# A graph layer and a mixture-attention layer on eight cores: final steps rewritten, row sums turned before they are inverted, ones rows written by ScalarE, orders replanned

### What does this kernel compute?

```python
def gnn(node_features, adj, weight, bias):                   # adj 2048 x 2048, 128 features
    neighbours = adj @ node_features
    edges = jnp.einsum('ij,ji->i', adj, adj)[:, None]
    return jnp.concatenate((node_features, neighbours, edges), axis=1) @ weight + bias

def ffn(x, ...):                                             # 4 heads, 4 experts, d = 32
    sx = jnp.einsum('bsh,ndh->bnsd', x, hl_w) + hl_b[None, :, None, :]
    pad = sx == 0
    q, k, v = ...                                            # q for each expert
    att = softmax(q @ k * d ** 0.5 + causal)
    qkv = jnp.where(pad[:, :, None], 0.0, att @ v)
    out = jnp.transpose(qkv, (0, 1, 3, 2, 4)).reshape(b, nh, s, ne * d)
    gs = softmax(jnp.einsum('bnsf,nef->bnse', out, gate_w) + gate_b[None, :, None, :], axis=-1)
    mixed = jnp.einsum('bnsed,bnse->bnsd', out.reshape(b, nh, s, ne, d), gs)
    resid = sx[jnp.arange(nh), jnp.arange(nh)]
    fx = layernorm(mixed + resid, ln_g, ln_b)                # per head, over d
    pm = fx == 0
    hx = relu(jnp.where(pm, 0.0, fx @ fc1_w.T + fc1_b))
    hx = jnp.where(pm, 0.0, hx @ fc2_w.T + fc2_b)
    hx = layernorm(hx + fx, fnorm_g, fnorm_b)
    fout = hx.reshape(b, s, h)
    fg = softmax(fout @ fgate_w.T, axis=-1)
    return (fout.reshape(b, s, nh, d) * fg[..., None]).reshape(b, s, h)

x = x + gnn(layernorm(x), adj, ...)
x = x + ffn(layernorm(x)[None], ...)[0]
```

### Which lines change?

- Gate and row sums: the weighted values are masked ("weigh", before "heads") and go to the gate products ("logits"), while the row sums are copied, turned per token ("sum_turn") and inverted. In the last group the row sums have a bank of their own (M0), and the two no longer wait for each other. The kept mask, the residual's turn and the gate bias (added by a product into the same bank, as a fifth part) are steps ahead of it.
- Sum over experts by two adds; the square of the first norm on VectorE; the variance scaled beside ScalarE's logarithm, which takes the scale itself.
- Second norm: "centre" is the block diagonal of I - 1/32. The products `back_x` and `back` give the centred rows; `back_y` and `back_g` give the rows times `fnorm_g` and, in 16 columns more, the output gate's parts per head. The output logits are these parts times the reciprocal deviations, summed, plus a bias part. The turn of the normalised rows, its copy and the product with `fgate` are gone.
- ScalarE's exponential sums its output; the last product and add are one instruction.
- The ones rows of the keys are written by ScalarE, before by GpSimd.
- `RANKS`, `REACH` and the planner's constants are new, so the order of instructions on every engine is new.

```diff
     for h in range(NH):
-        add(("key_ones", h), "POOL", 1.9, [("key_ones", h - 1)] if h else [], shared=True)
+        add(("key_ones", h), "ACT", 1.9, [("key_ones", h - 1)] if h else [])
...
-        add(("heads", g), "DVE", 0.67, [("sums", t // 2)])
-        add(("row_sums", g), "ACT", 0.4, [("heads", g)], free=("pv", min(i // 2 for i, x in enumerate(TILES) if x[0] == g)))
+        first = min(i // 2 for i, x in enumerate(TILES) if x[0] == g)
+        add(("kept", g), "DVE", 0.22, [("sxT", g)], shared=True)
+        apart = g == NG - 1
+        after = [("pv", t // 2), ("kept", g)] + ([] if apart else [("sums", t // 2)])
+        add(("weigh", g), "DVE", 0.45, after, free=("pv", first) if apart else None)
+        add(("row_sums", g), "ACT", 0.4, [("sums", t // 2)] + ([] if apart else [("weigh", g)]), free=None if apart else ("pv", first))
...
-ISSUE, LANDING, FLYING = 0.47, 2.0, 10
+ISSUE, LANDING, FLYING, SLOW, SLOW_UNTIL = 0.47, 2.3, 12, 1.2, 24.0
...
+                if kind == "key_ones":
+                    h = name[1]
+                    act.activation(keys[KR:KR + 4, h, :].rearrange("r (b c) -> r b c", c=P),
+                                   ones[KR:KR + 4, :].unsqueeze(1).to_broadcast([4, NT, P]), ACT.Copy).then_inc(s["key_ones"], 1)
...
-                        link(dve.reduce_sum(t["mixed"][:].rearrange("p n d -> p (n d)"),
-                                            t["shared"][:].rearrange("p e n d -> p (n d) e"), AX))
+                        link(dve.tensor_tensor(pair[:], shared[:, 0:2], shared[:, 2:4], ALU.add))
+                        link(dve.tensor_tensor(t["centred"][:], pair[:, 0], pair[:, 1], ALU.add))
...
-                        link(act.activation(t["ln_var"][:, k, :], t["var"][:, k, :], ACT.Ln, bias=eps[:, 1:2]))
+                        link(act.activation(t["ln_var"][:, k, :], t["sum"][:, k, :], ACT.Ln, bias=eps[:, 1:2], scale=1.0 / D))
...
+                    elif kind == "hidden":
+                        link(dve.tensor_scalar(t["hidden"][:], bank_of("fc1", f)[:, 0:P], w["fc1_b"], 0.0, ALU.add, ALU.max))
+                        dve.tensor_tensor(t["hidden_m"][:], t["hidden"][:], t["nonzero"][:], ALU.mult).then_inc(s["hidden"], 1)
...
-                        link(dve.scalar_tensor_tensor(out=t["fc_m"][:], in0=bank_of("fc2", f)[:, 0:P], scalar=w["fc2_b"],
-                                                      in1=t["nonzero"][:], op0=ALU.add, op1=ALU.mult))
-                        dve.tensor_tensor(t["fc_out"][:], t["fc_m"][:], t["fxT"][:], ALU.add).then_inc(s["fc_out"], 1)
+                        dve.scalar_tensor_tensor(out=t["fc_m"][:], in0=bank_of("fc2", f)[:, 0:P], scalar=w["fc2_b"],
+                                                 in1=t["nonzero"][:], op0=ALU.add, op1=ALU.mult).then_inc(s["fc_m"], 1)
...
+                        link(dve.tensor_tensor(t["out_part"][:], parts, spread(t["rstd"][:, 1, :], NH), ALU.mult))
+                        link(dve.reduce_sum(t["out_logit"][:], t["out_part"][:].rearrange("p n j -> p j n"), AX))
+                        dve.tensor_reduce(t["out_max"][:], t["out_logit"][:], AX, ALU.max, negate=True).then_inc(s["out_max"], 1)
...
+                        act.activation(t["out_exp"][:], t["out_logit"][:], ACT.Exp, bias=t["out_max"][:], accum_out=t["out_sum"][:]
+                                       ).then_inc(s["out_exp"], 1)
...
+                    elif kind == "back_x":
+                        pe.matmul(bank[:, 0:P], t["fxT"][:], w["centre"], start=True, stop=False, skip_group_check=True
+                                  ).then_inc(s["back_x"], 1)
+                    elif kind == "back_y":
+                        pe.matmul(bank[:, 0:BACK], t["fxT"][:], back_w, start=True, stop=False, skip_group_check=True)
+                        pe.matmul(bank[:, BACK:BACK + NH], w["fnorm_b_col"].to_broadcast([P, P]), w["fgate"], start=False, stop=True,
+                                  skip_group_check=True).then_inc(s["back_y"], 1)
                     elif kind == "back":
-                        pe.transpose(bank[:, 0:P], t["fc_out"][:], ident[:]).then_inc(s["back"], 1)
+                        pe.matmul(bank_of("back_x", f)[:, 0:P], t["fc_m"][:], w["centre"], start=False, stop=True,
+                                  skip_group_check=True).then_inc(s["back"], 1)
                     else:
+                        pe.matmul(bank_of("back_y", f)[:, 0:BACK], t["fc_m"][:], back_w, start=False, stop=True,
+                                  skip_group_check=True).then_inc(s["back_g"], 1)
```

More of the change, by code:

```diff
@@ L83 @@
 RANKS = {
[L84 to L89, removed]
@@ new lines @@
+    "stats1": (-65.44, -181.42, -145.12, 506.85), "rstd": (599.08, 0.34, -177.57, -161.12),
+    "refine": (-200.3, -47.87, -41.25, 77.4), "xn": (-241.1, -127.75, -146.58, -38.34),
+    "xn_b": (21.14, 27.02, -207.75, -134.11), "bias": (-184.75, 567.9, -306.04, -124.37),
+    "turn": (-181.49, -720.24, 235.45, -34.99), "xnT": (-132.59, 130.31, -10.67, 136.36),
+    "zero": (47.65, -179.4, -112.31, 526.14), "cols": (313.8, 23.07, -770.14, -183.26),
+    "edge_sum": (-18.69, -113.81, 254.23, 693.88), "nbr": (-77.18, 36.55, 536.73, 31.26),
@@ new lines @@
+    "pv": (830.56, 422.93, 493.11, -92.62), "add_pair": (13.32, -51.38, 11.27, 67.39),
+    "sums": (555.04, -13.22, -16.05, 55.46), "row_sums": (-596.64, -188.42, -5.33, 194.8),
+    "sum_turn": (4.58, -157.34, -422.04, -205.05), "logits": (-16.11, -63.74, 39.77, 167.76),
+    "mix_turn": (-167.88, -107.52, -760.26, 141.87), "gate_shift": (-34.0, -71.16, -190.71, -114.56),
+    "gate_exp": (554.85, 47.33, -57.39, 615.66), "shared": (24.16, 72.47, -44.52, 79.28),
[3 rows of a table added]
+    "fxT": (153.26, -584.88, -764.41, -47.64), "nonzero": (228.07, 22.28, 144.09, 465.31),
[4 rows of a table added]
@@ L284, in tasks @@
[L284 to L287, removed]
+        last = max(i for i, x in enumerate(TILES) if x[0] == HG * f + HG - 1)
+        line("resid", "PE", (2 * P, 0.2), ("sxT", HG * f + HG - 1), ("pv", last // 2), claim="ANY")
+        line("logits", "PE", (256, 0.4), ("weigh", HG * f + HG - 1), ("resid", f))
+        line("sum_turn", "PE", (256, 0.4), ("row_sums", HG * f + HG - 1), ("resid", f))
@@ L301, in tasks @@
[L301 to L308, removed]
+        line("hidden", "DVE", 0.6 if f else 1.5, ("fc1", f), ("nonzero", f), free=("fc1", f))
@@ new lines, in tasks @@
+        line("sum2", "DVE", 0.27, ("square2", f), shared=True)
+        line("var2", "DVE", 0.2, ("sum2", f), shared=True)
+        line("rstd2", "ACT", 0.55, ("sum2", f))
+        line("refine2", "DVE", 0.6, ("rstd2", f), ("var2", f), shared=True)
+        line("out_max", "DVE", 0.65, ("refine2", f), ("back_g", f))
+        line("out_exp", "ACT", 0.28, ("out_max", f))
+        line("fout", "DVE", 0.6, ("out_max", f), free=("back_y", f))
+        line("result", "DVE", 0.8 if f else 3.0, ("out_exp", f), ("fout", f), ("own_back", f), shared=True)
@@ L418, in schedule @@
             if us:
-                landed = max(landed, clock[on] + LANDING) + us
+                landed = max(landed, clock[on] + LANDING) + us * (SLOW if landed < SLOW_UNTIL else 1.0)
                 landings.append(landed)
@@ L562, in spread, with sums_of, last_pair @@
             return ap.unsqueeze(2).to_broadcast([P, ap.shape[1], n])
+        def sums_of(g):
+            return banks["M0"][:, 0:EQ] if g == NG - 1 else banks["O"][:, EQ:2 * EQ]
+        def last_pair(g):
+            return max(i for i, x in enumerate(TILES) if x[0] == g) // 2
         def bank_of(*name):
@@ L619, in _ @@
             pool.memset(zeros_bf[:], 0.0).then_inc(const_steps, 1)
[L620 removed]
+            for t in fin:
+                pool.memset(t["rstd"][:, 1, :], 1.0).then_inc(const_steps, 1)
+                pool.memset(t["inv"][:, NE, :], 1.0).then_inc(const_steps, 1)
+            pool.wait_ge(const_steps, 10)
             for m in (ident_bf, ident):
@@ L972, in _ @@
                                    ACT.Exp, scale=SCALE).then_inc(s["exp"], 1)
+                elif kind == "row_sums":
+                    g = name[1]
+                    if g < NG - 1:
+                        act.wait_ge(s["weigh"], nth("weigh", g))
+                    act.wait_ge(s["sums"], nth("sums", last_pair(g)))
+                    act.activation(of_group(row_sums, g), by_tile(sums_of(g)), ACT.Copy).then_inc(s["row_sums"], 1)
                 else:
@@ L1179, in _ @@
                     t = fin[f]
-                    bank = claim(name)
-                    if kind == "logits":
-                        pe.wait_ge(s["heads"], nth("heads", HG * f + HG - 1))
-                        pe.wait_ge(s["row_sums"], nth("row_sums", HG * f + HG - 1))
-                        for e in range(NE):
-                            n, at = NH * NE, NE * NE * NH + NH * e
-                            pe.matmul(bank[:, n * e:n * e + n], heads_out[:, f, e, :], w["gate"][:, n * e:n * e + n],
```

(26 more changed lines are left out.)

312 lines of the change are left out of this document (167 added, 145 removed), and 20 rows, old and new, of the table RANKS.

### What does the profiler show before the change?

How to read it: one execution, slowest core, us unless ns; L and a number is a source line. 1 busy time by engine, 2 the same in 40 slices (tenths; PEclk the granted TensorE clock), 3 DMA queues, 4 the chain that set the end, 5 groups by cost and what they waited for, 6 DMA issues and landing times.

```text
span 228.7 us, 4004 instructions; the slowest of 8 cores (225.2 to 228.7 us)
## 1 busy us (share of the span) xinstructions
PE 208.9 (91%) x1356; PEld 116.1 (51%) x1356; DVE 152.7 (67%) x436; ACT 105.3 (46%) x232; POOL 52.6 (23%) x40
## 2 busy tenths in 40 slices
PE   6489898988998979999999999999999999999992
PEld 2145334342544437456756656756665765654440
DVE  2344654247547698986799889898975687367444
ACT  3132310012339345973893767985624678521221
POOL 8604220000000000000000421536553287720000
PEclk9979999999999999999999999999999999997999
DMA  5999999999999985940000000000000000000000
GB/s 127 258 278 327 353 306 325 302 280 323 322 271 268 304 272 160 285 158 0 3 0 0 18 3 0 3 1 3 0 3 0 3 0 4 1 4 0 11 0 11
DMA packets 12292, 28.53 MB, mean 125 GB/s; under 512 B 1392, under 2 KB 3824, under 8 KB 12272
## 3 DMA queue, kind: packets, MB, share of 16 engines
q1 hardware_dynamic: 12272, 28.27, 40.6%
HBM read 28.01 MB, written 0.26 MB: 124 GB/s over the span
## 4 chain that ended last, share of the span: by engine, by line
PE 55%; DMA 19%; DVE 12%; SPq 4%; ACT 3%; issue 3%; POOL 2%; DVEq 0%; ACTq 0%; POOLq 0%
PE bank_A L1050 13%; DMA blocks<-adj_turned 10%; DMA strips<-adj_rows 10%; PE bank_O L1165 4%; PE bank_A L1018 4%; PE bank_S L1129 3%; PE bank_O L1174 3%; PE bank_S L1150 2%; PE bank_E L1064 2%; PE bank_A L1129 2%; SPq L595 2%; POOL probs L646 2%; SPq L587 2%; PE bank_A L1150 2%; PE bank_M L1129 2%
## 5 line engine op out<-in xcount | busy, mean ns | idle before, releaser
L646 POOL TENSOR_TENSOR probs<-probs 128x1024 f32<-128x1024 f32 (+2 forms) x20 | 38.6, 1936 | 133.9 <-PE bank_O L1165 132.7
L1050 PE MATMUL bank_A<-blocks,xn 128*128 128x512 f32 x128 | 62.5, 613 | 5.2 <-DVE xn L676 3.8
L698 DVE CUSTOM_DVE_ANT_0 strips<-strips,blocks 128x512 f32<-128x512 f32 (+3 forms) x40 | 23.7, 607 | 22.5 <-DMA strips<-adj_rows 22.2
L1050 PEld LDWEIGHTS bank_A<-blocks,xn 128*128 128x128 f32 x128 | 22.8, 193 | 30.0 <-issue 24.1
L747 DVE TENSOR_REDUCE chunk_max<-bank_S 128x1 f32<-128x512 f32 (+1 forms) x35 | 22.3, 646 | 3.0 <-PE bank_S L1129 2.8
L971 ACT ACTIVATE probs<-bank_S 128x512 f32<-128x512 f32 (+3 forms) x27 | 14.0, 525 | 11.3 <-PE bank_S L1150 5.6
L1165 PE MATMUL bank_O<-probs,v_all 128*32 128x256 f32 (+3 forms) x320 | 18.6, 351 | 0.6 <-ACT probs L971 0.6
L659 DVE BATCH_NORM_STATS2 stats<-x 128x6 f32<-128x128 f32 x32 | 7.0, 281 | 14.3 <-DMA x<-x_tokens 14.2
L1129 PE MATMUL bank_S<-keys,queries 96*128 96x512 f32 (+1 forms) x35 | 16.0, 456 | 0.4 <-DVE queries L763 0.4
L971 ACT ACTIVATE probs<-bank_A 128x512 f32<-128x512 f32 (+3 forms) x24 | 12.5, 526 | 3.3 <-PE bank_A L1150 3.0
L1165 PEld LDWEIGHTS bank_O<-probs,v_all 128*32 128x32 f32 x320 | 8.9, 109 | 7.0 <-issue 3.0
(11 more groups left out here) (225 smaller groups left out, 373.5 us busy)
## 6 DMA issues: line engine op xcount, KB each, us to landing
blocks<-adj_turned SPq DMA_DIRECT2D x32, 512.0 KB, 9.9
strips<-adj_rows SPq DMA_DIRECT2D x28, 256.0 KB, 9.9
x<-x_tokens SPq DMA_DIRECT2D x4, 256.0 KB, 9.7
strips<-adj_rows SPq DMA_DIRECT2D x4, 192.0 KB, 7.7
pack<-weights SPq DMA_DIRECT2D x1, 653.5 KB, 18.0
strips<-adj_rows SPq DMA_DIRECT2D x4, 128.0 KB, 8.6
pack<-weights SPq DMA_DIRECT2D x1, 320.0 KB, 11.1
strips<-adj_rows SPq DMA_DIRECT2D x4, 64.0 KB, 8.6
```

Source lines behind the costliest of these rows:

```text
L646: pool.tensor_tensor(total, total, more, ALU.add).then_inc(s["add_pair"], 1)
L698: dve.tensor_tensor_reduce(out=strip, in0=strip, in1=blocks[:, n % BLOCK_RING, j % BLOCK_TILES, cols], scale=1.0, scalar=0.0, op0=ALU.mult ...
L1050: last = pe.matmul(bank[:], xn[:, first + j, :], blocks[:, n % BLOCK_RING, j, :], start=i == 0 and j == 0, stop=i == BLOCKS - 1 and j == B ...
```

### How long did it take before?

| | us |
|---|---|
| median of 3 runs | 230.86 (230.29 to 231.38) |
| the profiled execution | 230.47 |
| its span, slowest core (core 3) | 228.7 (cores 225.2 to 228.7) |
| PE busy | 208.9 (91%) |
| DVE busy | 152.7 (67%) |
| ACT busy | 105.3 (46%) |
| POOL busy | 52.6 (23%) |

### Did it help?

| | before | after |
|---|---|---|
| median, runs beside each other on one chip | 231.12 (230.29 to 231.82) | 233.84 (233.01 to 237.68) |
| the profiled execution | 230.47 | 233.96 |
| its span, slowest core | 228.7 | 232.2 |
| core spans | 225.2 to 228.7 | 223.7 to 232.2 |

What follows compares the result with a forecast made beforehand. Loads, then TensorE, were taken to bound the kernel up to about 200 us, then a 25 us chain of dependent steps. Its terms gave 5.0 us, with reordering about 5.5 us off 230.86: 225.3 us, range 222.3 to 229.0.

Steps and rivals of the forecast that it cites:

- the 200 us ahead of the chain: Stretch before the final chain: bound by loads, then by TensorE, busy 29.44 of 30 us in the stretch shown.
- a way to the other side: Before the final chain: replanned orders leave TensorE idle 3 to 4% more of 200 us, ending near 232.5 us; chance slower 0.06.
- The chain itself: Last 25 us, second half of the tokens: small steps each waiting for the one before, so nearly every removed step counts.
- Gate products ahead of the row sums: From 203.57 to 206.64: gate products run before row sums are complete, leaving a copy and four turns; saves 1.6 us.
- Bias add folded into the gate products, sum over experts by two adds, the square kept on VectorE and the variance scaled beside ScalarE: Second half's final chain: these cheaper small steps, including the 1.03 us sum over experts, together save 1.0 us.
- Centring by a matrix: From 219.54: add, turn, sum and subtraction, 1.4 us, become one product; saves 0.8 us.
- Output logits that come ready: From 222.98 to 225.17: 2.2 us are replaced by ready logits scaled in three steps of 0.2 us; saves 1.6 us.
- Filler products in front of the turn and the first half's last steps inside the chain: Second half's chain: turn at 216.41 starts 1.2 us after its input; a new order may win 1 us of such delays.
- its first term: Start of the final chain: gate products run before the row sums are complete; saves 1.6 us.
- The rival that the order as a whole was at fault: Whole kernel, experiments' rival: new order with added steps is worse, old order would gain; no chance given.

### Why was the prediction wrong?

The forecast was 225.3 us; the kernel took 233.8 us.

**The main cause: one wait in the queue that issues the loads.** The replanned order of SyncE put a read of the core's own rows right behind the write of the same rows, ahead of the last 12 of the adjacency loads. On the slowest core the write was issued at 75.9 us behind loads in flight and landed 8.7 us later; SyncE, the engine that issues, stood for 7.3 to 9.3 us on the eight cores. On the slowest core VectorE then stood 4.2 us for a strip, until 93.9 us, and TensorE 3.7 us behind it; after that TensorE's granted clock was 0.57 between 96 and 100 us. Four cores ended 4.6 to 7.8 us behind their neighbours. With that read moved behind the last load the changed kernel took 0.9885 of the time before instead of 1.0107, and with the read left in place but without anything to wait for 0.9891. Both ways the difference is 2.2%, about 5 us.

**The failed step** was to take the 200 us ahead of the chain as unchanged, from a stretch (120 to 150 us) in which TensorE was busy 29.44 of 30 us. That stretch stayed as full (29.76 of 30 us) and said nothing about 60 to 100 us, where the loads decide and where a new order of the issuing queue acts. The prediction itself began by saying that the loads come first, and then priced no stretch of them.

It did name a way to the other side, with a chance of 0.06: a replanned order that leaves TensorE idle for 6 to 8 us more ahead of the chain, and ends near 232.5 us. The time came out near that, the mechanism only in part. Ahead of the last add TensorE stood idle for 14.6 of 211.65 us on the slowest core, about as long as on the slowest of the kernel before (14.45 of 202.95 us). What grew was the busy time, from 188.5 to 197.1 us, at a mean granted clock of 0.97 against 0.99 and with the added products. Against its own neighbour, which ran the same program and ended at 224.4 us, the slowest core was idle for 5.4 us longer (14.6 against 9.2 us), 3.7 us of it behind the late strip, and busy for 2.5 us longer (197.1 against 194.6 us), a part of which is more time at 1.2 GHz. Busy times, slowest core and neighbour (window, length, then PE, PEld, DVE, ACT, POOL, granted clock, DMA share, GB/s):

```profile
0.00:211.65 211.65, 197.06 (x1281) 113.43 (x1282) 139.88 (x391) 108.03 (x224) 46.11 (x41) 0.97 0.44 135
```

```profile
0.00:203.83 203.83, 194.60 (x1281) 111.80 (x1282) 140.26 (x391) 108.08 (x224) 46.04 (x41) 0.97 0.46 140
```

**The chain itself, term by term.** From the end of the last pair add to the end of the span it went from 24.75 to 20.55 us on six cores, 4.2 us where about 5.5 us were forecast, and from 25.75 to 20.55 us on the two others, on which the terms below were measured.

- Gate products ahead of the row sums, 1.6 us forecast: nothing came. The prediction let them run while the row sums were still incomplete, so that only a copy and four turns would follow these. (It counted eight products and eight turns before; the code has four of each, and the trace two records for each.) From the end of the last add to the reciprocal of the sums 3.7 us passed before and 3.9 us after. The gate products no longer depend on the sums, but on TensorE they stand with the residual's turn, the bias product and four more turns ahead of the last two sets of row sums, so these began 1.3 us after the add had ended (212.94 us), and the chain goes through them. A step that isn't needed still delays when it is first in the engine's order. This is the term that was mis-sized.
- Bias add folded into the gate products, sum over experts by two adds, the square kept on VectorE and the variance scaled beside ScalarE, 1.0 us forecast: about 0.7 us. The two adds took 0.42 and 0.29 us against 1.03 us for the reduction.
- Centring by a matrix, 0.8 us forecast: 0.84 us from the feed-forward output to the centred rows.
- Output logits that come ready, 1.6 us forecast: 2.22 us became 0.62 us, 1.6 us.
- Filler products in front of the turn and the first half's last steps inside the chain, 1 us forecast: 2.1 us, since the turn now starts 0.1 us behind its input (1.2 before, on these two cores) and the first half's result no longer lies between (1.1 us). On the six other cores of the kernel before the turn already came about 0.15 us behind its input, so there this term gave 1.1 us, and that is the difference between 5.2 and 4.2 us. The prediction had read the turn from one of the two cores that had this delay.

**The balance.** On the core that ends last, the chain gave 5.2 us and 8.7 us were lost ahead of it, so its span went from 228.7 to 232.2 us. Without the wait the sum is another. The chain gives 4.2 us on most cores. With the read behind the last load, the last add ends at 202.4 us on the mean of the cores, against 202.0 us in the kernel before: 0.4 us lost by the new order and the steps added to it. (Up to the row sums of group 1, near 150 us, the new order is 1.7 us ahead; from there to the last add it loses 2.0 us.) That leaves 3.8 us, but the slowest core of the eight decides, and it gained less in the profiled execution (span 225.8 against 228.7 us, 2.9 us, with the others at 221.7 to 223.5); the ratio 0.9885 of the timed runs is 2.7 us. The wait in the queue then cost 2.2%, 5 us, on top: 1.0107, or 2.5 us slower. Without it the kernel would have taken about 228.2 us (0.9885 of 230.86), inside the range given and still 2.9 us above the 225.3 us: 1.3 us of that from the chain (its first term fell short by 1.7 us, the others together gave about 0.4 more), 0.4 us ahead of it, and a remainder of 1.2 us that lies in the scatter of the cores, since the slowest decides.

**The rival that the order as a whole was at fault falls.** With the old order kept for all common steps and only the new final steps in place, the kernel took 1.0113 of the time before, not less, and with the first half's final steps in the old places as well it took 235.4 us beside 231.7. In the first of these TensorE waited 2.3 us for the first half's turn, since VectorE's steps ahead of it met GpSimd's adds. With the turn four score products later that wait was at most 0.5 us, and the ratio 0.9985, still no gain that can be measured. In the first and the last of these three the last pair add ended 3.8 us later than before on the mean of the cores, which is about what the chain saved. The new order lost 0.4 us there once the one wait was gone.

**What stays open** is why one core of each pair took the loss. The queue stood about as long on all eight cores, but in all four pairs the core that went on later (by 1.3 to 3.2 us) was the one whose strips then landed slowly, in 6.9 to 8.3 us against 4.7 to 5.8 us; core 2 received 206 GB/s between 90 and 96 us and core 3 279 GB/s. In other timed runs it wasn't always the even core. In this one the slower core of each pair was already 0.4 to 2.9 us late near 60 us, ahead of the wait. The Trainium skill, "HBM Reference", "Specifications (TRN2)", says that the two cores of a pair share the bandwidth of their memory. That the core which goes on first takes it from its neighbour fits the order of landing, but it was only argued: no run had one core of a pair alone, and the two together moved 485 GB/s in that window and 619 GB/s between 76 and 80 us, so their sum shows no ceiling.

With the same write and read ahead of the last strips in the kernel before, the write was issued at 81.8 us with nothing of the earlier loads in flight, landed after 2.1 us, the first strip landed in 3.4 us (one core's figures), and the ratio was 1.0016 (0.9978 to 1.0054). The place of the pair alone therefore doesn't cost; which of the other conditions is needed (the loads in flight ahead of the write, how late the queue goes on, how slowly the strips land) was not separated.

### What carries over to other kernels?

When a change replans the orders, look first at the issuing queue: a transfer that waits for an earlier transfer of the same queue holds back every load behind it for as long as the earlier one takes to land through what is in flight, so such a read belongs behind the last load (another queue would be a second way, which no run here tried). The kernel before had such a wait of 3.2 to 4.4 us as well; with only blocks behind it and the strips ahead of it, TensorE stayed busy for 15.00 of the 15 us from 90 to 105 us. The share of busy TensorE in one full stretch is no bound for the stretches that loads decide; read one window for each. And a step freed of a dependence gains only if the engine's order no longer has it ahead of the step that the chain needs.

### What did the runs show of the hardware?

- A write of 32 KB landed 7.8 to 9.6 us after its issue on the eight cores of the changed kernel, with loads in flight, 4.8 to 6.0 us after it in the kernel before, and 1.7 to 3.0 us after it in the kernel before with write and read moved ahead of the last strips, where it was issued 8 us or more after the last load. The Trainium skill, "DMA: Bandwidth & Descriptors", "Two DMAs through the same engine are not ordered", tells to make the issuing engine wait for the first transfer's semaphore before it issues the dependent one. The kernel does that, and the trace shows its price: 7.7 us of the whole queue on the slowest core.
- A small VectorE step on data in SBUF that starts while GpSimd's pair add runs lasts about as long as that add: in the changed kernel on core 1 the scaled variance and the refinement (0.17 and 0.16 us alone, at the end of the kernel), beside two adds:

```profile
180.97 2.37 POOL L674 TENSOR_TENSOR probs<-probs 128x1024 f32<-128x1024 f32 x1 [4.33 <-PE bank_O L1214]
181.23 2.14 DVE L851 TENSOR_SCALAR var<-sum 128x4 f32<-128x4 f32 x1
...
183.79 2.21 DVE L697 SCALAR_TENSOR_TENSOR rstd<-newton,rough 128x4 f32<-128x4 f32 x1
```

  TensorE then waited 1.6 us for the first half's turn. The kernel before has such steps, too (a scaled variance of 2.13 us on core 3). A reduction beside such an add took 1.10 us against 1.03 us alone. The Trainium skill, "SBUF — State Buffer", "Who interferes with whom", calls it an exclusive lock on a pair of ports that the two share, which an operation with two inputs in SBUF or a fast form of `tensor_scalar` needs and `tensor_reduce` never does; the traces agree in all three. So the replacement of the reduction by two adds is worth 0.3 us where GpSimd is quiet, at the end of the kernel, and cost 1.7 us where it wasn't, in the kernel with the old order (2.50 and 0.29 us against 1.10 us).
- After TensorE had stood for 2.4 to 4.5 us near 93 us, its granted clock was 0.57 to 0.59 between 96 and 100 us on three cores of the changed kernel; on a fourth, which had stood for 2.7 us, it stayed at 1.00.
